# Audio tower on one core: joined product ahead of the keys, a tap moved to ScalarE, gelus and factors reordered

### What does this kernel compute?

```python
def tok(x):                              # block 1, per batch
    h = conv1d(x, w_dw, taps=7) + b_dw   # one filter per channel
    h = relu(w_pw @ h + b_pw); h = maxpool_pairs(h)        # 375 tokens
    return layernorm(real(fft2(h)))
def attn(x):                             # block 2, 12 heads of 64
    w = heads(x @ w_qkv)
    logits = sum((w / norm_over_tokens(w))**2) * temp
    Pi = softmax(logits); dots = Pi_norm @ w**2
    return (-(w * Pi) / (1 + dots)) @ w_out + b_out
def ffn(x):                              # block 3
    normed = ln(x); scores = sigmoid(normed @ Wr + br)
    chosen = the 56 tokens of the lowest score
    attn_out = attention(q, k, v of normed) @ Wo + bo      # for the chosen
    mix_out = (normed + scores * pooled) @ Wm + bm         # for the others
    h = x + where(chosen, attn_out, mix_out)
    return h + gelu(ln(h) @ W1 + bf1) @ W2 + bf2
h = tok(x); h = h + attn(ln(h)); out = h + ffn(ln(h))
```

### What was edited?

The third part of the product of values and mix goes to `xb[1]` in place of `zb[2]` and the whole product runs ahead of the keys, which swap their banks; the score transposes and the second Fourier product come before the up-products 1 and 2. The first tap of the convolution is an activation on ScalarE. Gelus 0 and 1 stand before the copy of the score row. The factors are computed in two halves of three groups; ScalarE waits for the first half alone, and TensorE waits for VectorE's half only before the fourth term. GpSimd's residual sums wait for the scores in place of the score transposes. Three terms of the down-product move behind `spread(p, 3)`, and on VectorE the row of unselected scores behind the input of block 2, whose bank moves from `zb[2]` to `xb[1]`.

```diff
+        def joined(t):
+            return zb[0:P, t] if t < 2 else xb[0:P, 1]
         def xh_bank(c):
-            return zb[:, 2] if c == 0 else yb[:, 1]
+            return xb[:, 1] if c == 0 else yb[:, 1]
 # VectorE
-        if k == 0:
-            ins = dve.tensor_scalar(dw[0:C, c, :], src, w_dw[:, c, 0:1], w_dw[:, c, K:K + 1], ALU.mult, ALU.add)
+            def attention_factors(b, h):
+                part = slice(3 * h, 3 * h + 3)
+                dve.wait_ge(*dots_done.of(b, 3 * h + 3))
+                dve.tensor_tensor(natt[:, part], dots[:, part], u[:, part, N], ALU.mult)
+                dve.tensor_scalar(natt[:, part], natt[:, part], -1.0, -1.0, ALU.mult, ALU.add)
+                dve.reciprocal(natt[:, part], natt[:, part])
...
-                taps = ((0, 4), (4, 5), (5, 6), (6, 7), (7, 7), (7, 7))
+                taps = ((1, 4), (4, 5), (5, 6), (6, 7))
+                if front:
+                    second_norm(p)
+                if middle:
+                    queries(q)
+                if front:
+                    front_input(p)
                 if middle:
                     unselected_scores(q)
-                if front:
-                    second_norm(p)
-                if middle:
-                    queries(q)
-                if front:
-                    front_input(p)
...
                 if front:
+                    attention_factors(p, 0)
                     token_products(p, 5, 6)
+                    attention_factors(p, 1)
                     scaled_weights(p)
 # GpSimd
-                    pool.wait_ge(*sb_ready.of(q))
+                    pool.wait_ge(*sc_steps.of(q))
 # ScalarE
+            def first_tap(b):
+                ...
+                for c in range(CT):
+                    act.activation(dw[0:C, c, :], x_in[:, c, 0:S], ACT.Identity, scale=w_dw[:, c, 0:1], bias=w_dw[:, c, K:K + 1])\
+                       .then_inc(dw_first.sem, 1)
...
-                act.wait_ge(*att_steps.of(b))
+                act.wait_ge(*att_steps.of(b, 3))
...
+                first_tap(w)
                 if front:
                     spectrum_parts(p)
                 if middle:
-                    keys_values(q)
+                    values_keys(q)
...
-                if middle:
-                    copy_scores(q)
                 if last:
                     gelus(r, 0)
                     gelus(r, 1)
+                if middle:
+                    copy_scores(q)
+                if last:
                     gelus(r, 2)
 # TensorE
             def token_out(b):
-                pe.wait_ge(*woa_done.of(b))
                 pe.wait_ge(*woa_act_done.of(b))
                 for t in range(T):
                     for j in range(IT):
+                        if t == 0 and j == 3:
+                            pe.wait_ge(*woa_done.of(b))
...
+                for t in range(T):          # values_keys: the product first
+                    if t == 2 and p is not None:
+                        pe.wait_ge(*fcs_done.of(p))
+                    o = joined(t)[:, 0:DV + D]
...
                 if middle:
-                    keys_values(q, p)
+                    values_keys(q, p)
+                if middle:
+                    score_sums(q)
+                if front:
+                    over_channels(p, q)
                 if last:
                     forward_up(r, 1)
-                if middle:
-                    score_sums(q)
-                if front:
-                    over_channels(p)
-                if last:
                     forward_up(r, 2)
...
+                if front:
+                    spread(p, 2)
+                if middle:
+                    values(q, 1)
+                if front:
+                    spread(p, 3)
                 if last and front:
                     for j in range(3, IT):
                         forward_down(r, 1, j)
-                if front:
-                    spread(p, 2)
-                if middle:
-                    values(q, 1)
-                if front:
-                    spread(p, 3)
```

More of the change, by code:

```diff
@@ L176, in audio_tower @@
         pads, highs, lows = signal("pads"), signal("highs"), signal("lows")
-        dw_done = signal("dw_done", CT * (K))
+        dw_first, dw_done = signal("dw_first", CT), signal("dw_done", CT * (K - 1))
         dw_part = signal("dw_part", CT * K * (T - 1))
@@ L190, in audio_tower @@
         pib_ready, u_done, dots_done = signal("pib_ready", IT), signal("u_done", IT), signal("dots_done", IT)
-        att_steps, woa_done, woa_act_done = signal("att_steps", 3), signal("woa_done"), signal("woa_act_done")
+        att_steps, woa_done, woa_act_done = signal("att_steps", 6), signal("woa_done"), signal("woa_act_done")
         o_ready = signal("o_ready", 2)
@@ L379, in depthwise @@
                     return
[L380 to L383, removed]
                 for k in range(k0, k1):
                     for c in range(CT):
-                        src = x_in[:, c, k:k + S]
-                        if k == 0:
-                            ins = dve.tensor_scalar(dw[0:C, c, :], src, w_dw[:, c, 0:1], w_dw[:, c, K:K + 1], ALU.mult, ALU.add)
-                        else:
[L390 to L393, removed]
+                        if k == 1:
+                            dve.wait_ge(*dw_first.of(b, c + 1))
+                        else:
+                            dve.wait_ge(*dw_done.of(b, CT * (k - 2) + c + 1))
+                        dve.scalar_tensor_tensor(out=dw[0:C, c, :], in0=x_in[:, c, k:k + S], scalar=w_dw[:, c, k:k + 1],
+                                                 in1=dw[0:C, c, :], op0=ALU.mult, op1=ALU.add).then_inc(dw_done.sem, 1)
             def depthwise_first():
@@ L398, in depthwise_first @@
                 for t in range(T):
-                    sem = dw_done.sem if t == T - 1 else dw_part.sem
-                    base = 0 if t == T - 1 else CT * K * t
+                    last = t == T - 1
                     f0, f1 = 2 * P * t, 2 * P * (t + 1)
@@ L407, in depthwise_first @@
                             else:
-                                dve.wait_ge(sem, base + CT * (k - 1) + c + 1)
+                                if not last:
+                                    dve.wait_ge(dw_part.sem, CT * K * t + CT * (k - 1) + c + 1)
+                                elif k == 1:
+                                    dve.wait_ge(*dw_first.of(0, c + 1))
+                                else:
+                                    dve.wait_ge(*dw_done.of(0, CT * (k - 2) + c + 1))
                                 ins = dve.scalar_tensor_tensor(out=dst, in0=src, scalar=w_dw[:, c, k:k + 1], in1=dst,
                                                                op0=ALU.mult, op1=ALU.add)
-                            ins.then_inc(sem, 1)
+                            ins.then_inc((dw_first if k == 0 else dw_done).sem if last else dw_part.sem, 1)
             def split_low(k):
@@ L531, in dots_of @@
                                          op0=ALU.mult, op1=ALU.add, accum_out=dots[:, j:j + 1]).then_inc(dots_done.sem, 1)
+            def attention_factors(b, h):
+                part = slice(3 * h, 3 * h + 3)
+                dve.wait_ge(*dots_done.of(b, 3 * h + 3))
+                dve.tensor_tensor(natt[:, part], dots[:, part], u[:, part, N], ALU.mult).then_inc(att_steps.sem, 1)
+                dve.wait_ge(*att_steps.of(b, 3 * h + 1))
+                dve.tensor_scalar(natt[:, part], natt[:, part], -1.0, -1.0, ALU.mult, ALU.add).then_inc(att_steps.sem, 1)
+                dve.wait_ge(*att_steps.of(b, 3 * h + 2))
+                dve.reciprocal(natt[:, part], natt[:, part]).then_inc(att_steps.sem, 1)
             def scaled_weights(b):
@@ L536, in scaled_weights @@
                     dve.wait_ge(rest_in.sem, REST)
[L537 to L543, removed]
+                dve.wait_ge(*att_steps.of(b))
                 dve.tensor_tensor(w_oa[:, 3:IT], w_out[:, 3:IT], natt[:, 3:IT].unsqueeze(2).to_broadcast([128, IT - 3, D]), ALU.mult)\
@@ L599, in block_mix @@
                     dve.wait_ge(*v_done.of(b, k + 1))
-                    dve.tensor_tensor(zed[:, t0:t1, :], zb[0:P, t0:t1, DV:DV + D], zed[:, t0:t1, :], ALU.add).then_inc(zm_done.sem, 1)
+                    src = zb[0:P, 0:2, DV:DV + D] if k == 0 else joined(2)[:, DV:DV + D].unsqueeze(1)
+                    dve.tensor_tensor(zed[:, t0:t1, :], src, zed[:, t0:t1, :], ALU.add).then_inc(zm_done.sem, 1)
             def ranks(b):
@@ L749, in step @@
                     spectrum_norm(p)
-                if middle:
-                    unselected_scores(q)
                 if front:
@@ L757, in step @@
                     front_input(p)
+                if middle:
+                    unselected_scores(q)
                 if first(p):
@@ L788, in step @@
                 if front:
+                    attention_factors(p, 0)
                     token_products(p, 5, 6)
+                    attention_factors(p, 1)
                     scaled_weights(p)
```

(73 more changed lines are left out.)

### What does the profiler show before the change?

One profiled execution on the slowest core, in us unless ns is written; L12 is line 12 of the kernel. 1 busy time (PEld: TensorE's weight loads), 2 busy tenths in 40 slices (PEclk: granted clock), 3 DMA queues, 4 the chain that ended last, 5 costly groups with the idle time before them and its releaser, 6 DMA issues.

```text
span 591.6 us, 8840 instructions
## 1 busy us (share of the span) xinstructions
PE 492.6 (83%) x2992; PEld 409.7 (69%) x2992; DVE 437.3 (74%) x1256; ACT 233.2 (39%) x611; POOL 68.4 (12%) x67
## 2 busy tenths in 40 slices
PE   1637497969989998989889988999899979867786
PEld 1425376649777787778876876797778867756676
DVE  6778669786987897888888888788788485853340
ACT  0134113542447135722483256424571358113621
POOL 0010001101120003001210112011200040001000
PEclk9987599798989998999999999999899999978889
DMA  8430100010001000010001000100000000000001
GB/s 241 127 115 1 39 1 2 0 40 2 0 1 41 7 14 2 7 34 19 0 0 39 19 0 0 39 19 0 0 0 9 12 1 0 2 21 0 2 6 34
DMA packets 8392, 13.26 MB, mean 22 GB/s; under 512 B 1911, under 2 KB 6834, under 8 KB 8365
## 3 DMA queue, kind: packets, MB, share of 16 engines
q1 hardware_dynamic: 8365, 12.92, 7.8%
HBM read 10.61 MB, written 2.30 MB: 22 GB/s over the span
## 4 chain that ended last, share of the span: by engine, by line
PE 58%; DVE 22%; ACT 8%; issue 7%; POOL 2%; DMA 1%; ACTq 0%; DVEq 0%; SPq 0%; POOLq 0%
PE xb L1211 9%; PE zb L1109 8%; PE xb L1153 6%; PE yb L1372 4%; POOL rs L828 2%; DVE dw L409 2%; PE zb L1320 2%; DVE junk L530 2%; PE xb L1192 2%; DVE w_sq L522 2%; PE xb L1116 2%; PE xb L1143 2%; ACT w_sq L915 2%; PE zb L1101 2%; PE xb L1144 2%
## 5 line engine op out<-in xcount | busy, mean ns | idle before, releaser
L391 DVE SCALAR_TENSOR_TENSOR dw<-x_in,w_dw_sb,dw 96x750 f32<-96x750 f32 x84 | 78.7, 991 | 0.4
L828 POOL TENSOR_TENSOR rs<-ve,half 125x3 f32<-125x3 f32 (+1 forms) x32 | 33.5, 1046 | 384.2 <-DVE ve L374 310.0
L1211 PE MATMUL xb<-scratch,w_sq 128*125 128x192 f32 x288 | 52.5, 344 | 10.7 <-ACT scratch L926 10.7
L1211 PEld LDWEIGHTS xb<-scratch,w_sq 128*125 128x125 f32 x288 | 50.4, 200 | 13.0 <-DVE scratch L544 13.0
L1372 PE MATMUL yb<-w_sb,gelu 128*125 128x192 f32 x252 | 48.1, 334 | 0.0
L1372 PEld LDWEIGHTS yb<-w_sb,gelu 128*125 128x125 f32 x252 | 42.6, 193 | 1.2 <-issue 1.2
L1116 PE MATMUL yb<-n2T,w_sb 128*128 128x376 f32 x48 | 21.6, 450 | 17.4 <-ACT gelu L1009 13.5
L1153 PE MATMUL xb<-dft_n_sb,pooled_h 125*96 125x376 f32 x96 | 34.0, 506 | 1.0 <-DVE pooled_h L425 0.9
L522 DVE TENSOR_TENSOR w_sq<-w_s,xb 128x376 f32<-128x376 f32 x48 | 25.2, 538 | 9.5 <-PE xb L1203 9.5
L1009 ACT ACTIVATE gelu<-yb,b_sb 128x375 f32<-128x375 f32 x48 | 26.7, 571 | 12.6 <-PE yb L1124 11.7
L1003 ACT ACTIVATE n2T<-zb 128x375 fp32r<-128x375 f32 (+1 forms) x16 | 7.7, 481 | 60.5 <-PE zb L1101 60.3
(11 more groups left out here) (204 smaller groups left out, 1226.3 us busy)
## 6 DMA issues: line engine op xcount, KB each, us to landing
x_in<-in_x SPq DMA_DIRECT2D x8, 567.0 KB, 4.2
out<-res_f SPq DMA_DIRECT2D x7, 281.2 KB
gelu<-in_w_qkv SPq DMA_DIRECT2D x1, 768.0 KB, 6.5
gelu<-in_w SPq DMA_DIRECT2D x1, 768.0 KB, 4.3
w_out_sb<-in_w_out SPq DMA_DIRECT2D x1, 576.0 KB
w_sb<-in_w SPq DMA_DIRECT2D x1, 576.0 KB
rows_sb<-in_rows SPq DMA_DIRECT2D x1, 504.0 KB
dft_n_sb<-in_dft_n SPq DMA_DIRECT2D x1, 493.5 KB
```

What stands on the lines that cost most here:

```text
L391: ins = dve.scalar_tensor_tensor(out=dw[0:C, c, :], in0=src, scalar=w_dw[:, c, k:k + 1], in1=dw[0:C, c, :], op0=ALU.mult, op1=ALU.add)
L828: pool.tensor_tensor(out_[:], in_[:], half3[:] if len(in_.shape) == 3 else half3[:, 0, :], ALU.pow).then_inc(rs.sem, 1)
L1211: ins = mm(o, u[:, j, tok(t)], w_oa[:, j, :], start=(j == 0), stop=(j == IT - 1))
```

### What were the times without the change?

| | before |
|---|---|
| median of three runs | 594.25 us |
| the profiled execution, its own time | 593.38 us |
| its span in the trace | 591.6 us |
| PE (TensorE matmul) busy | 492.6 us, 83% |
| DVE (VectorE) busy | 437.3 us, 74% |
| ACT (ScalarE) busy | 233.2 us, 39% |
| POOL (GpSimd) busy | 68.4 us, 12% |
| chain that ended last | PE 58%, DVE 22%, ACT 8%, issue 7%, POOL 2% |
| mean granted TensorE clock | 0.935 |

### Did it help?

Change in run time: -4.9%.

The changed kernel takes 566.74 us, the median of four runs (565.48 to 570.28), beside 596.62 us (593.9 to 599.33) for the kernel before in the same comparison. The ratio is 0.951, with a 95% interval from 0.944 to 0.958. A second comparison on another chip gave 0.943 (0.938 to 0.948). The profiled execution took 567.25 us, its span is 565.5 us.

A forecast was written before the change was run, and what follows sets the result against it. TensorE was taken as nearly saturated, so only its idle time could be won: 1.6 us in each of six full steps (9.6 us), plus 1 us, minus 1.5 us, is 9.1 us, so 585 us (580 to 591).

The forecast's parts named there:

- The middle of the step: TensorE's 1.56 us wait for a gelu behind ScalarE's copy of the score row; 1.3 us of it counted as gain.
- The tap as a helper: Convolution's first tap, taken from VectorE (1.24 us a step), helps keep its comparisons early; about 1.6 us in ScalarE's idle time.
- The end of the step: TensorE's 0.75 us wait for ScalarE's scaled weights goes, but it stops for VectorE's half; 0.3 us counted.
- The late order: The moved down-product terms, counted as nothing.
- The deduction of 1.5 us for the row of unselected scores: Taken off the sum for what is lost again behind that row, now in front of the attention maxima.
- The shorter steps: Steps other than the six full ones, to give perhaps 1 us in all.
- The way to the other side: First tap and third product part's wait for spectrum copies stop TensorE about 2 us a step: 597 us; slower by over 1%: 0.06.

### Why was the prediction wrong: the right waits, each sized too small?

The main cause of the measured gain: in each of the six full steps (those in which three batches are in work) TensorE lost two waits that lay on the path, 1.56 us for a gelu in the middle and 0.75 us for the scaled weights at the end, and the chain around them got shorter, so that a step at the full clock fell by 2.96 us (62.23 to 59.27 us). Six steps gave 17.4 of the 26.1 us of span; the step without feed-forward gave 3.1 us and the draining part 7.2 us, not all of it the change's, while the stretch ahead of these steps took 1.7 us more.

The prediction counted 1.6 us a full step, 9.6 us for six, and 1 us for the shorter steps, took 1.5 us off again, and said 585 us (580 to 591); the ratio was 0.951, or 566.7 us. It had the direction and the two places right. What failed are terms of its sum: a full step is worth 2.96 us and not 1.6, since the wait at the end was kept for more than half by a misread row, the middle was sized too small and the late order was put at nothing; the shorter steps are worth several times the 1 us; and nothing is lost again where 1.5 us were taken off.

- **The middle of the step, 1.3 us predicted, 1.83 measured.** The mechanism was right: gelu 0 stood behind a copy that waited for VectorE, and TensorE waited 1.56 us for the gelu. On TensorE, only this wait was taken as gain, and less than all of it. Yet the rank sums came 1.84 us earlier, 0.84 of it already at the score transposes, which no longer stand behind an up-product. None of the edits tried alone makes this. With the gelus alone ahead, the kernel before gained 1.78 us at the rank sums but 0.70 us a step, since VectorE's own chain, held 0.43 us by GpSimd, was the next limit; releasing GpSimd earlier as well gave 0.53 us more. The new order on TensorE, with that release but without the gelus, gave 1.01 us.
- **The tap as a helper, right.** The prediction had it keep VectorE from becoming the limit, and gave it no price. Alone on the kernel before it gained nothing (597.7 us, ratio 1.004); put back on VectorE in the changed kernel it cost 0.48 us a step, because the second Fourier product then waits for a bank that VectorE reads late, and starts 0.44 us later. It took 1.91 us on ScalarE, where about 1.6 was estimated, in idle time.
- **The end of the step, 0.3 us predicted, 0.91 measured.** The prediction had TensorE's wait of 0.75 us for the scaled weights go, but TensorE stop again for VectorE's half of them "after three of 36 matmuls". This step failed by a misread row. The 36 records are 18 terms (three tiles of six), two records to a term, so the fourth term begins with the seventh record. In the trace of the changed kernel the fourth record starts at 374.68 us and the seventh at 375.16, and VectorE's half was done between them, at 375.01 (374.25 + 0.76). So the stop never came, and the wait went whole. The factors alone gave 0.73 us a step on the kernel before, and cost 0.70 us when undone.
- **The late order, nothing predicted, 0.38 us measured** from the token logits to the replaced rows. The prediction weighed the moved down-product terms alone and didn't price a line in ScalarE's order that takes the token exponential ahead of the second turned copy. With both moves undone a step grew by 0.34 us; which of the two carries it wasn't tried apart. Behind the output product 0.15 us of all this is lost again.
- **The deduction of 1.5 us for the row of unselected scores, nothing measured.** From the transposes of block 2's input to the token logits a step takes 11.88 us before and 11.89 after, so the row costs nothing on the path there; it was not moved by itself in any run.
- **The shorter steps, 1 us predicted.** The step without feed-forward gave 3.1 us (2.3 us with the factors alone: TensorE's wait ahead of the output product there fell from 2.05 to 0.42 us). In the drain the wait for gelu 0 was 4.16 us, longer than in a full step, and fell to 1.43. With the gelus alone ahead the drain took 64.0 us at a mean granted clock of 0.82, beside 66.8 at 0.83 before, so 2.8 of its 7.2 us owe nothing to the clock. A sum over the full steps alone misses such places.
- **The way to the other side**, a stop of 2 us for the spectrum copies, didn't occur: ScalarE had been free for 1.33 us when the spectrum copies could start, and the third part of the product began 2.41 us after the first two (333.19 to 330.78), whose twelve records would take about 2.1 us at the pace of the third part (six in 1.07 us), an estimate: a stop of a few tenths.

The parts nearly add up: undone one by one in the changed kernel they cost 0.85 (gelus), 0.70 (factors), 0.48 (tap) and 0.34 us (late order), 2.37 of the 2.96 us. The rest, 0.59 us, would be the order on TensorE with what belongs to it; that order wasn't undone in the changed kernel, so this share is argued and not shown.

What stays open: the score row put back ahead of the gelus cost 12 us in the median time, and its full steps and its drain account for 7 of them, which is about what the one traced execution took more (7.5 us). The other five executions ran at a lower mean granted clock (0.922 to 0.933, beside 0.939) and left no trace, so whether the clock makes the rest isn't shown.

### What carries over to other kernels?

Where one engine is close to saturated, take every wait of that engine that stands on the chain at its full length, and then ask which engine's own chain is the next limit; the gelus alone won 0.70 of 1.78 us for that reason, and releasing GpSimd earlier won 0.53 us more. Count the records of a row against the loop before using their number: two records per term turned a wait that goes away into one that seemed to stay. Before filling a gap, ask what the moved work was covering where it stood: logits moved into a gap of 1.52 us uncovered a wait of 0.65 us for another engine's copy, and with a smaller product moved there alone the step fell by 0.07 us only, since VectorE's next operation became the limit.

### What did the runs show of the hardware?

A wait of 1.5 us on TensorE can cost more than its length. Behind waits of 1.52 and 1.56 us the same matmul took 0.52 us in place of 0.33 (granted clock at the lower of its two levels, 1.2 for 2.4 GHz) for some 3 us, in some steps and not in others: in the kernel before three of the six full steps took 63.2 to 63.8 us at a mean granted clock of 0.97, beside 62.0 to 62.3 us at 1.00. In the kernel before with only the first tap moved no full step escaped. With the gelus ahead and GpSimd released early four of six were stretched and the ratio to the kernel before was 0.988, beside 0.982 with the gelus alone, where none was (the intervals overlap), although a step at the full clock was 0.53 us shorter. In the changed kernel TensorE still waits 1.52 us a step for the transposes of block 2's input. In the two versions of it that moved work into this wait it is gone or down to 0.86 us, and the clock fell there in none of twelve full steps. But six waits of 1.6 us with the gelus alone were followed by no fall either, so what decides between one step and the next isn't shown. The Trainium skill, TensorE: Matmul & The Clock Gate, section A second HAM failure mode: psum-queue depth-cycling, describes a bf16 kernel in which TensorE's short idle times between groups of matmuls come often enough that the clock swings between half and full rate, at a loss in throughput. These traces agree in so far as the granted clock swings between its two levels behind idle times of 1.5 us, here in fp32. So a step is best compared at the full clock, and the gain of a removed wait may be larger in the time than in the step.
